# Attention's second epilogue handed out in pieces through the first gate/up stage

## The diff under test

The second epilogue's body becomes a list of pieces (`epi_items`). The two reciprocals stay in front of the gate/up stage; the other 25 entries (8 scalings by 1/S, 8 blocks of Wo with their statistics, the row arithmetic, two broadcasts, 4 pieces of the `xh` update, 4 empty ones) go ahead of the 23 entries of chunk 1's statistics in the list that the first gate/up stage hands out. Two entries per block are now taken instead of one, so 48 entries meet 24 blocks. The deferred pieces use PSUM banks 0 to 3, the gate/up pair starts in banks 6 and 7 instead of 4 and 5, the squares go to `xst`, and the hidden blocks lie in another order in `zr`, so that each overwrites only what is no longer read. The first epilogue runs as before.

```diff
+                def epi_recips(ci):
...
+                def epi_items(ci, ybks, ibks, lbank, defer):
+                    if defer:
+                        y2ap, y2buf = xst[:, 512:1024], bXST[2]
...
                     for pr in range(NP):
+                        def _ia(pr=pr, ibank=ibks[pr % 2]):
+                            # c_eselT, c_eselB matmuls into PS[ibank]; an *= PS[ibank] on DVE
+                        items.append(_ia)
                     for d_ in range(NDC):
+                        def _wo(d_=d_, ybk=ybks[d_ % 2]):
+                            # 16 Wo matmuls into PS[ybk]; DVE add; ACT square;
+                            # 2 matmuls of the sums into PS[lbank]
+                        items.append(_wo)
+                    items.append(lambda: rowmath_r(bPS[lbank], PS[lbank][0:1, :],
+                                                   PS[lbank][64:65, :], LN_EPS_3, 0.0))
+                    items.append(None)
+                    items.append(_mu3)     # broadcast, copy to mub
+                    items.append(None)
+                    items.append(_r3)      # broadcast, copy to rub
+                    items.append(None)
+                    for dp in range(4):
+                        items.append(_pb)  # two d_ each, 4 DVE operations per d_
+                    return items
+
+                def att_epilogue(ci):
+                    epi_recips(ci)
+                    for it in epi_items(ci, (4, 6), (5, 7), 5, False):
+                        if it is not None:
+                            it()
...
-                h_ap = [zr[:, 4096 + k * 512: 4096 + (k + 1) * 512] for k in range(NHC)]
+                def h_region(k):
+                    if k < 8:
+                        return 12288 + k * 512
+                    if k < 16:
+                        return 8192 + (k - 8) * 512
+                    return 4096 + (k - 16) * 512
+                h_ap = [zr[:, h_region(k): h_region(k) + 512] for k in range(NHC)]
...
                 att_heads(1, inject=it0)
-                att_epilogue(1)
+                if _DEFER:
+                    epi_recips(1)
+                    epi1_gu = epi_items(1, (0, 2), (1, 1), 3, True)
...
-                            gu_inject = _gfull[:_gn]
+                            gu_inject = epi1_gu + _gfull[:_gn]
...
                     for hc in range(NHC):
...
-                        gB = 4 + 2 * (hc % 2)
+                        gB = 4 + 2 * ((hc + 1) % 2)
...
                         if hc + 1 < NHC:
                             emit_guw_cast(hc + 1)
                         pop_gu()
                         # silu on ACT, product on DVE
...
+                        pop_gu()
```

More of the change, by code:

```diff
@@ L119 @@
 _NOQB = _os.environ.get("KMK_NOQB", "0") == "1"
+_NODEF = _os.environ.get("KMK_NODEF", "0") == "1"
 _LIMS = {"s": 0, "qkv_w": 0.2, "qkv_k": 0.4, "k2a": 0.45, "k2b": 0.5, "k2c": 0.55, "qkv_k2": 0.6, "qkv": 1, "attn0": 2, "half0": 3, "seq0": 4, "full": 99}
@@ L749, in att_epilogue @@
                     E_("v", _rec(64, 72), reads=[bPS[5]], writes=[bINV])
-                    for pr in range(NP):
[L751 to L760, removed]
@@ L762, in att_epilogue @@
-                    for d_ in range(NDC):
[L763 to L812, removed]
@@ new lines, in epi_items, with _mu3, _r3, _pb @@
+                def epi_items(ci, ybks, ibks, lbank, defer):
+                    xcol = ci * 512
+                    slot = ci % 2
+                    if defer:
+                        y2ap, y2buf = xst[:, 512:1024], bXST[2]
+                    else:
+                        y2ap, y2buf = y2_ap, y2B
+                    items = []
+                    for pr in range(NP):
+                        def _ia(pr=pr, ibank=ibks[pr % 2]):
+                            E_("t", lambda t, d=PS[ibank][0:64, :]: t.matmul(
+                                d, c_eselT[pr], invs[:], start=True, stop=True, tile_position=(0, 0)),
+                                reads=[bINV, bCB], writes=[bPS[ibank]])
+                            E_("t", lambda t, d=PS[ibank][64:128, :]: t.matmul(
+                                d, c_eselB[pr], invs[:], start=True, stop=True, tile_position=(0, 64)),
+                                reads=[bINV, bCB], writes=[bPS[ibank]])
+                            E_("v", lambda v, d=an_ap[pr], i=PS[ibank][:]: v.tensor_tensor(
+                                d, d, i, AluOpType.mult),
+                                reads=[bPS[ibank]], writes=[anB[pr]])
+                        items.append(_ia)
+                    for d_ in range(NDC):
+                        def _wo(d_=d_, ybk=ybks[d_ % 2]):
+                            for pr in range(NP):
+                                wT = wob[:, pr * 1024 + d_ * 128: pr * 1024 + d_ * 128 + 64]
+                                wB = wob[:, pr * 1024 + d_ * 128 + 64: pr * 1024 + d_ * 128 + 128]
+                                E_("t", lambda t, pr=pr, d=PS[ybk][0:64, :], w=wT, a=an_ap[pr]: t.matmul(
+                                    d, w, a, start=(pr == 0), stop=(pr == NP - 1), tile_position=(0, 0), skip_group_check=True),
+                                    reads=[bWO[pr], anB[pr]], writes=[bPS[ybk]])
+                                E_("t", lambda t, pr=pr, d=PS[ybk][64:128, :], w=wB, a=an_ap[pr]: t.matmul(
+                                    d, w, a, start=(pr == 0), stop=(pr == NP - 1), tile_position=(0, 64), skip_group_check=True),
+                                    reads=[bWO[pr], anB[pr]], writes=[bPS[ybk]])
+                            yb = zc_ap[slot][d_]
+                            E_("v", lambda v, d=yb, y=PS[ybk][:]: v.tensor_tensor(
+                                d, d, y, AluOpType.add),
+                                reads=[bPS[ybk]], writes=[zcB[slot][d_]])
+                            E_("s", lambda s, a=yb: s.activation(y2ap, a, ACT.Square),
+                               reads=[zcB[slot][d_]], writes=[y2buf])
+                            E_("t", lambda t, d_=d_, a=yb: t.matmul(
+                                PS[lbank][0:64, :], c_ones64, a,
+                                start=(d_ == 0), stop=(d_ == NDC - 1), tile_position=(0, 0), skip_group_check=True),
+                                reads=[bCB, zcB[slot][d_]], writes=[bPS[lbank]])
+                            E_("t", lambda t, d_=d_: t.matmul(
+                                PS[lbank][64:128, :], c_ones64, y2ap,
+                                start=(d_ == 0), stop=(d_ == NDC - 1), tile_position=(0, 64), skip_group_check=True),
+                                reads=[bCB, y2buf], writes=[bPS[lbank]])
+                        items.append(_wo)
+                    items.append(lambda: rowmath_r(bPS[lbank], PS[lbank][0:1, :],
+                                                   PS[lbank][64:65, :], LN_EPS_3, 0.0))
+                    items.append(None)
+                    def _mu3():
+                        bcast_f32(lbank, rowa, bROWA)
+                        E_("v", lambda v: v.tensor_copy(mub[:], PS[lbank][:]),
+                           reads=[bPS[lbank]], writes=[bMUB])
+                    items.append(_mu3)
+                    items.append(None)
+                    def _r3():
+                        bcast_f32(lbank, rowb, bROWB)
+                        E_("v", lambda v: v.tensor_copy(rub[:], PS[lbank][:]),
+                           reads=[bPS[lbank]], writes=[bRUB])
+                    items.append(_r3)
+                    items.append(None)
+                    for dp in range(4):
+                        def _pb(dp=dp):
+                            for d_ in (2 * dp, 2 * dp + 1):
+                                tslot = d_ % 2
+                                tt = tsc[:, tslot * 512:(tslot + 1) * 512]
+                                yb = zc_ap[slot][d_]
+                                E_("v", lambda v, a=yb, d=tt: v.tensor_tensor(
+                                    d, a, mub[:], AluOpType.subtract),
+                                    reads=[bMUB, zcB[slot][d_]], writes=[bTS[tslot]])
+                                E_("v", lambda v, d=tt: v.tensor_tensor(
+                                    d, d, rub[:], AluOpType.mult),
+                                    reads=[bRUB], writes=[bTS[tslot]])
+                                gcol = sgb[:, d_:d_ + 1]
+                                bcol = sgb[:, 8 + d_:8 + d_ + 1]
+                                E_("v", lambda v, d=tt, g=gcol, b=bcol: v.tensor_scalar(
+                                    d, d, g, b, AluOpType.mult, AluOpType.add),
+                                    reads=[bGB], writes=[bTS[tslot]])
+                                xsl = xh[:, d_ * 1024 + xcol: d_ * 1024 + xcol + 512]
+                                E_("v", lambda v, x=xsl, d=tt: v.tensor_tensor(
+                                    x, x, d, AluOpType.add),
+                                    reads=[bTS[tslot], bXH[d_][xcol // 512]], writes=[bXH[d_][xcol // 512]])
+                        items.append(_pb)
```

(20 more changed lines are left out.)

## The computation

```python
# x: (16, 2048, 1024) f32; 16 heads of 64
def attn(x, Wq, Wk, Wv, Wo, gamma, beta):      # x here is layernorm(x_in)
    q, k, v = (einsum('bsd,hde->bhse', x, W) for W in (Wq, Wk, Wv))
    attn = softmax(where(causal, q @ k.T / sqrt(64), -inf))
    heads = (attn @ v).transpose(0, 2, 1, 3).reshape(B, S, H * E)
    y = x + heads @ Wo
    mu, var = mean(y), mean(square(y - mu))
    return (y - mu) * rsqrt(var + 1e-3) * gamma + beta

def ffn(x, w_gate, w_up, w_down):              # int32 weights / 127; 3072 hidden
    h = silu(x @ w_gate.T) * (x @ w_up.T)
    return h @ w_down.T

x = x + attn(layernorm(x), ...)
x = x + ffn(layernorm(x), ...)
```

## The kernel as it stood

| | before |
|---|---|
| median of 2 runs | 4250.42 us |
| profiled execution, its own time | 4243.38 us |
| its span, slowest core | 4241.9 us |
| busy PE / DVE / ACT | 63% / 35% / 35% |
| spans of the 8 cores | 4175.4 to 4241.9 us |
| mean granted TensorE clock, by core | 0.829 to 0.844 |

### Profiler output for the unedited kernel

The page is one execution under the profiler, slowest core; times in us unless marked ns, Lnnn a source line. Parts: engine busy times, 40 slices in busy tenths (PEclk is TensorE's granted clock), DMA queues, the critical chain, the costliest instruction groups (busy, mean ns, idle before and its releaser), DMA issues.

```text
span 4241.9 us, 45129 instructions; the slowest of 8 cores (4175.4 to 4241.9 us)
## 1 busy us (share of the span) xinstructions
PE 2656.8 (63%) x14352; PEld 1137.0 (27%) x14352; DVE 1490.0 (35%) x2815; ACT 1481.9 (35%) x1792; POOL 341.0 (8%) x644
## 2 busy tenths in 40 slices
PE   1466455667857657587824555565878574676877
PEld 0122222223323223233301222132333231332332
DVE  3523444442222342432126334544321225324321
ACT  0210224333336357243312103152433461672433
POOL 0000000012210000022200000000222000000222
PEclk6757678889979789799956976687999797897999
DMA  5101200057750000067761030000677300002676
GB/s 146 43 1 48 67 1 1 11 177 225 226 156 1 1 1 11 15 214 228 226 183 42 11 85 20 1 6 16 212 228 228 106 1 0 11 1 69 219 228 213
DMA packets 125733, 389.82 MB, mean 92 GB/s; under 512 B 14528, under 2 KB 14656, under 8 KB 125504
## 3 DMA queue, kind: packets, MB, share of 16 engines
q0 software_dynamic: 88064, 318.81, 23.6%
q1 hardware_dynamic: 37440, 68.12, 5.4%
HBM read 370.10 MB, written 16.78 MB: 91 GB/s over the span
## 4 chain that ended last, share of the span: by engine, by line
PE 28%; DMA 21%; DVE 19%; ACT 17%; issue 12%; SPq 1%; DVEq 1%; ACTq 1%; POOL 0%; POOLq 0%
ACT zr L711 9%; DMA wstag<-wu 9%; DMA wstag<-wd 6%; PE ps L588 3%; PE ps L476 3%; PE ps L520 3%; PE ps L904 3%; PE ps L901 2%; PE ps L326 2%; PE ps L770 2%; PE ps L693 2%; ACT wdbb L948 2%; PE ps L666 2%; DMA xh<-x 2%; DVE zr L719 1%
## 5 line engine op out<-in xcount | busy, mean ns | idle before, releaser
L711 ACT ACTIVATE zr<-ps,bbias 128x1024 bf16<-128x1024 f32 (+1 forms) x592 | 619.2, 1061 | 253.2 <-PE ps L696 206.9
L901 PE MATMUL ps<-zr,wgbb 128*128 128x512 bf16 x1536 | 614.9, 400 | 145.4 <-DVE wgbb L827 145.4
L904 PE MATMUL ps<-zr,wubb 128*128 128x512 bf16 x1536 | 612.5, 399 | 130.8 <-ACT wubb L829 128.3
L666 PE MATMUL ps<-zr,vb 128*64 128x512 bf16 (+3 forms) x1280 | 376.8, 365 | 236.1 <-DVE zr L719 150.8
L829 ACT ACTIVATE wubb<-wstag 128x1024 bf16<-128x1024 int32 x192 | 202.7, 1056 | 601.0 <-DMA wstag<-wu 502.8
L957 PE MATMUL ps<-zr,wdbb 128*128 128x512 bf16 x1536 | 346.7, 379 | 74.2 <-ACT wdbb L948 73.6
L696 PE MATMUL ps<-qsb,kb 128*64 128x512 bf16 (+3 forms) x1280 | 372.1, 376 | 0.0
L693 PE MATMUL ps<-qsb,kb 128*64 128x512 bf16 (+3 forms) x1280 | 370.0, 374 | 0.0
L818 POOL DMA_DIRECT2D wstag<-wu x192 | 103.3, 538 | 3223.2 <-DVE zr L719 2241.3
L672 PE MATMUL ps<-zr,cbt 128*64 128x512 bf16 (+3 forms) x1280 | 356.9, 376 | 0.0
L913 DVE TENSOR_TENSOR zr<-xst,ps 128x512 bf16<-128x512 bf16 x192 | 132.0, 688 | 584.4 <-ACT xst L911 583.8
(11 more groups left out here) (103 smaller groups left out, 3795.9 us busy)
## 6 DMA issues: line engine op xcount, KB each, us to landing
wstag<-wg POOLq DMA_DIRECT2D x192, 512.0 KB, 4.9
wstag<-wu POOLq DMA_DIRECT2D x192, 512.0 KB, 4.8
wstag<-wd POOLq DMA_DIRECT2D x192, 512.0 KB, 4.6
xh<-x SPq DMA_DIRECT2D x128, 256.0 KB, 7.3
o<-xh POOLq DMA_DIRECT2D x64, 256.0 KB, 3.4
tsc<-wk SPq DMA_DIRECT2D x32, 256.0 KB, 2.8
tsc<-wv SPq DMA_DIRECT2D x32, 256.0 KB, 2.7
tsc<-wq SPq DMA_DIRECT2D x32, 256.0 KB, 2.8
```

The costliest lines, as they stand in the source:

```text
L666: w=vsl, p=pap, st=first_av[ar0], tp=av_tp: t.matmul(d, w, p, start=st, stop=False, tile_position=tp, skip_group_check=True),
L711: E_("s", lambda s, d=pap, a=PSB[tslot2][:, 0:512 + n], b=bb: s.activation(d, a, ACT.Exp, bias=b, scale=0.125), reads=[bPS[2 * tslot2], bP ...
L901: E_("t", lambda t, dc=dc, w=wgsl, z=z3_ap[dc], d=PS[gB][:]: t.matmul(d, w, z, start=(dc == 0), stop=(dc == NDC - 1)), reads=[bWG[wsl], z3 ...
L904: E_("t", lambda t, dc=dc, w=wusl, z=z3_ap[dc], d=PS[uB][:]: t.matmul(d, w, z, start=(dc == 0), stop=(dc == NDC - 1)), reads=[bWU[wsl], z3 ...
```

## Measured

Run time went down by 2.7%.

The changed kernel takes 4145.34 us (median of 11 runs, 4120.49 to 4236.48); the kernel before, measured again beside it, 4260.52 us (10 runs, 4230.34 to 4307.62). The ratio is 0.9729, with a 95% interval of 0.9688 to 0.9769: about 115 us less, 2.7%. Comparisons leave out executions in which a die ran at a lower clock; the nine of the changed kernel that remain have a median of 4136.1 us. The forecast was 4180 us, between 4110 and 4235; the time lies inside, and the gain is larger than the 70 us of the likeliest case. A gain of over 2% had been given a chance of 0.34, and one within 2% a chance of 0.62.

The account below looks back on a forecast made before the run. Transfers and casts were taken to pace the gate/up stage, with block 1's cast held behind the epilogue. Removing 68 us and giving back 51 (27 + 16 + 7 + 1) saves 17 us at four places: 4180 us, range 4110 to 4235.

Parts of the forecast that it names:

- the likeliest case: Whole kernel: 17 us saved at each of four places, 70 us in all, giving 4180 us, 1.6% less.
- What comes free: Gate cast of block 1 follows the reciprocals, at about 797.3 instead of 865.6, removing 68 us at each place.
- The output projection's pieces: Eight Wo pieces, 3.9 us each, two a block: four blocks take 11.7 us instead of 4.9, giving back 27 us.
- The update of xh: VectorE's 22.8 us fall on two blocks, each 12.8 us instead of 4.9, giving back 16 us a place.
- The row arithmetic: Row arithmetic and broadcasts, 8 us where they stood alone, give back about 7 us a place.
- The scalings: Scalings handed out in the gate/up stage give back 1 us a place.
- transfers and casts paced the stage: First gate/up stage: 4.9 us a block, while TensorE is busy only about 3.9 us a block.
- The way to a slower kernel that was feared: Wo pieces wait for ScalarE's square behind an up cast: 5 us more each, about 4340 us; slower by over 2%: 0.04.

## Looking back

### Why the prediction was right, and where its terms were off

**The main cause.** In what follows a place is the stretch from the second epilogue's reciprocals to product 23 of the first gate/up stage; there are four in a run, and "product n" is VectorE's multiplication for hidden block n. The kernel is faster because the work of the second attention epilogue, which held up the second block of the gate/up stage for 75.4 us, now runs in pieces inside that stage. The gate cast of that block comes 68.6 us sooner and the pieces give 46.4 us back, so 22.2 us remain at each of four places, 89 us in all, and the median core is 89 us faster (4116.6 against 4206.0 us). With all the other edits kept and only this epilogue put back in front, a place took 186.4 us again, against 188.2 in the kernel before and 166.0 in the changed one.

**What comes free: right, 68 us forecast, 68.6 measured.** It was said that the gate cast of block 1, which in VectorE's queue stood behind the whole epilogue, would follow the reciprocals. It comes 6.8 us after their start.

**The output projection's pieces: right, 27 us forecast, 28 measured.** Each of the eight pieces was taken as 3.9 us of TensorE's time, because products, addition, square and sums follow one another. TensorE's timeline in the changed kernel shows it (L774 and L777 are the products; L786 and L790 the two sums; L949 is the next block's gate product):

```profile
790.24 0.40 PE L774 MATMUL ps<-zr,wob 128*64 128x512 bf16 x1
...
793.10 0.38 PE L786 MATMUL ps<-zr,cbt 128*64 128x512 bf16 x1 [0.94 <-DVE zr L781]
793.82 0.38 PE L790 MATMUL ps<-xst,cbt 128*64 128x512 bf16 x1 [0.34 <-ACT xst L784]
793.82 0.40 PE L774 MATMUL ps<-zr,wob 128*64 128x512 bf16 x1
...
797.69 0.38 PE L790 MATMUL ps<-xst,cbt 128*64 128x512 bf16 x1 [0.45 <-ACT xst L784]
798.00 0.39 PE L949 MATMUL ps<-zr,wgbb 128*128 128x512 bf16 x1
```

Two pieces last from 790.24 to 798.00, 7.8 us as forecast. From product 4 (794.26) to product 7 (828.85) each block holds two of them and takes 11.5 us, against 11.7 forecast and 4.55 before (18.2 / 4): 7.0 more for a pair, 28 for four pairs.

**The update of xh: right, 16 us forecast, 13.5 measured.** Its 22.8 us on VectorE fall between three casts of gate weights, which follow each other at 12.6 us instead of 4.9 (12.8 were forecast). Handed out alone, with all the rest in front, it moved the first cast 23 us forward and saved 7.3 us at a place, of which the other edits' 1.8 us (two entries handed out per block) are a part.

**The row arithmetic: mis-sized, 7 us forecast, about 1 measured.** This is the term of the sum that was furthest off. From product 3 to product 10, where all eight projection pieces and the row arithmetic with its broadcasts lie, blocks grew by 28.7 us (24.4 + 4.3), and 28 of them are the projection's. The forecast charged nearly the 8 us that the chain takes when nothing else runs, though TensorE hardly waits for it. In the changed kernel it has two blocks of matmuls to do meanwhile (L327 is the first broadcast, L949 and L952 are gate and up products):

```profile
832.28 0.38 PE L790 MATMUL ps<-xst,cbt 128*64 128x512 bf16 x1 [0.46 <-ACT xst L784]
...
839.51 1.02 PE L327 MATMUL ps<-rowa,cft 128*128 128x512 f32 x2
...
841.53 0.38 PE L949 MATMUL ps<-zr,wgbb 128*128 128x512 bf16 x1 [1.00 <-DVE wgbb L853]
```

Between the last sums and the broadcast no wait stands: 32 gate and up matmuls run back to back, with the chain on ScalarE and VectorE beside them (832.99 to 837.92). What is left are the two broadcasts and 1.0 us of wait for a cast. That wait is the chain's end: the cast stands behind product 8 in VectorE's queue, and product 8 behind a silu that ScalarE can start only at 839.22, after the chain and a table load. Of such loads, 1.28 us each, the new order needs two more at a place (24 on core 7 against 16), since a silu now stands between attention's exponentials and this chain; the forecast had no term for them, and their 2.6 us of ScalarE's time are hidden but for their share in this 1.0 us. All of it fits almost wholly into what the three blocks used to wait for transfers: without transfers it costs 3.4 us (below).

**The rest.** The scalings and the ends of the stage gave back 4.2 us (1.0 + 1.7 + 1.5) where 1 us was forecast for the scalings.

**The sum.** Forecast was 68 - 51 = 17 us at a place, measured 68.6 - 46.4 = 22.2: the row arithmetic was 6 us too high, the update 2.5 us too high, the rest 3 and the projection 1 us too low, so that the misses cancel in part. Four places give 89 us, not 70; that alone is 2.1%, just beyond the 2% within which the time was held likelier to stay (0.62 against 0.34). The slowest core, which the metric goes by, gained 115 us in the first measurement. For the 26 us between, the forecast had no term, and the places hold nothing of them; with the places' 89 us alone the time would have been about 4172 us, also inside the range of 4110 to 4235, so the range owes nothing to them. In the profiled run of the kernel before, core 7 arrived at the first place 28 us after core 4, at a granted clock of 0.71 against 0.78 and with the same instructions. A second measurement, both kernels on one chip, gave a ratio of 0.9732 (0.9660 to 0.9804) and 89 us for the median core. How far the slowest core lies behind the others varies from run to run; whether the change lessens it stays open.

**Why slack was there to fill.** The forecast argued that transfers and casts paced the stage at 4.9 us a block while TensorE needed 3.9. With the weight transfers of blocks 2 to 23 left out, the kernel before runs blocks 3 to 7 in 14.7 us instead of 18.2, 3.7 a block, and a place in 166.7 us instead of 188.2. The changed kernel without them takes 157.0 us instead of 166.0. Transfers thus cost 21.5 us a place before and 9.0 us after; this part of the gain, 12.5 us, is waiting that the pieces fill. The other 9.7 us come from engines working side by side, and the two runs without transfers (one of each) say which. The update of `xh` kept VectorE for 22.8 us and makes the blocks over it grow by 15.9 (26.7 against 10.8), 6.9 less. The row arithmetic and the broadcasts were 8 us and cost about 3.4: products 3 to 10 take 34.5 us more (60.4 against 25.9), and four pairs of projection pieces make 31.1 of them (11.44 against 3.67 us a block). The scalings took 5.9 us (797.3 to 803.2) and cost 3.8. The projection itself overlaps nothing: 31.1 us against 31.4 alone. The last ten blocks pay 4.3 us back, for they now handle two entries each.

**The way to a slower kernel that was feared** (a chance of 0.04) was that a piece's square, behind an up cast in ScalarE's queue, would wait for a transfer each time. It did not: from product 3 to product 7 the blocks took 42.6 us with transfers and 42.5 without. At 11.5 us a block no transfer was waited for to any effect.

**It was not the clock.** The granted clock over a place rose from 0.86 to 0.94 on core 7, and TensorE's busy time fell from 128.3 to 121.8 us, which bounds what a clock could give at 6.5 us. With idle time filled by matmuls that nobody reads and no work moved, a place took 187.7 us on the mean of cores 1 and 4 (182.6 to 192.2), against 188.2 before, at a granted clock of 0.90 to 0.97 in seven of these eight places; over all eight cores it took 186.3 us against 187.6. The kernel took 1.0015 times the time before (0.9959 to 1.0070).

### What to carry to other kernels

When work stands in every engine's queue ahead of a stage that does not need its result at once, cut it into pieces and hand them out: what remains of its length is its chain less the slack of the stage it moves into (46.4 of 68.6 us here), so estimate it per piece, by the engine whose queue the piece blocks. A serial chain of small operations costs little there if the engine that paces the stage has other work meanwhile; a chain that this engine itself has to wait through, as in the projection pieces, costs nearly its full length (28 of 31.4 us). Before the gain of the slowest core is put down to a change, compare the median core, and the cores' arrival at the first instruction that the change touches.

### What the runs showed of the hardware

- The same instructions up to the first place took 762.1 us on one core and 790.5 on another of the same execution, at granted clocks of 0.78 and 0.71; TensorE's busy time was 369.8 and 410.3 us. The eight cores of that execution reached the first place between 749.0 and 790.5 us, and finished in the same order but for two neighbours (4175.4 to 4241.9 us).
- A higher granted clock did little for a stretch bound by waits among engines: with 0.90 to 0.97 in seven of eight places instead of 0.85 to 0.87, a place took 187.7 us in the mean (182.6 to 192.2) instead of 188.2 (184.9 to 192.2).
- A switch of ScalarE's tables took 1.28 us with no gap behind it. The row arithmetic in the changed kernel, on ScalarE:

```profile
835.27 1.28 ACT L319 ACT_TABLE_LOAD   x1 [1.09 <-DVE tsc L317]
836.57 0.63 ACT L319 ACTIVATE tsc<-tsc 1x512 f32<-1x512 f32 x1
837.29 0.63 ACT L321 ACTIVATE rowb<-tsc 1x512 f32<-1x512 f32 x1
837.92 1.28 ACT L959 ACT_TABLE_LOAD   x1
```

The Trainium skill, "ScalarE: Activation LUTs", section "What ACT_TABLE_LOAD costs", gives 1283 ns for a load and 1380 ns more for draining the engine. The 1.28 us agree. A drain of that length does not show here: the next instruction begins 0.02 us after the first load, and the second load begins as the instruction ahead of it ends (837.29 + 0.63 = 837.92). The measurement decides, 1.3 us a switch.
